# Perceiver block: WO's weight units in other raw slots, and attention's turns regrouped

## What was changed

The first four units of WO no longer go to slots 0 to 3, but to the four slots whose units are freed first (2 to 5); the loop of loads starts one ring later. In the list of attention the value blocks stand after key unit 1 of a batch (batch 1 has a second one after key unit 4; one stands after value unit 1 of sequence 3). In front of the block stands `turn_o`; `turn_weights` follows it before key unit 2; `turn_block` moves from value unit 1 to value unit 2, where `turn_new_weights` stands. The late product of new values of batch 7 moves from key unit 3 to key unit 1. ScalarE's copies and VectorE's row scale follow.

```diff
-            if u == (4 if what == "keys" else 2) and extra:
+            if u in extra:
                 yield "block", None, next(blocks)
 
-    units = list(stretch("keys", 0, False))
+    units = list(stretch("keys", 0, ()))
     for s in range(B):
         if s + 1 < B:
-            units += stretch("keys", s + 1, s < 6)
-        units += stretch("values", s, s in (1, 3))
+            units += stretch("keys", s + 1, (1, 4) if s == 0 else (1,) if s < 6 else ())
+        units += stretch("values", s, (1,) if s == 3 else ())
...
-HALVES = {("keys", 7, 3): 0, ("keys", 7, 5): 1, ...
+HALVES = {("keys", 7, 1): 0, ("keys", 7, 5): 1, ...
...
+WO_SLOTS = tuple(k % SLOTS for k in range(U_WO - SLOTS, U_WO - SLOTS + RING))
...
         if k < U_WO:
             slot = k % SLOTS
+        elif k < U_WO + RING:
+            slot = WO_SLOTS[k - U_WO]
         else:
             slot = k % RING
...
-            for k in range(RING):
+            for k in range(2 * RING):
                 load(U_WO + k, w_d[W_WO + k])
-            with sp.Fori(0, (U_FFN + NE * PER_EXPERT - U_WO) // RING - 1) as i:
+            with sp.Fori(0, (U_FFN + NE * PER_EXPERT - U_WO) // RING - 2) as i:
...
 # TensorE
-                turned_blocks = 0
+                turned_blocks, turn_after = 0, None
                 for n, (what, b, u) in enumerate(ATTENTION):
                     k = U_KEYS0 + n
+                    if what == "keys" and u == 1 and b > 1:
+                        turn_after = b - 2
                     if what == "block":
+                        if turn_after is not None:
+                            turn_o(turn_after)
+                            turn_after = None
+                        if ATTENTION[n - 1][:2] == ("keys", 1) and turned_blocks < blocks_before(n):
+                            turn_block(turned_blocks, 0)
+                            turned_blocks += 1
                         value_block(u, k)
...
-                        if u == 2 and s > 0:
-                            turn_o(s - 1)
-                        if u == 3 and s >= 0:
+                        if u == 2 and turn_after is not None:
+                            turn_o(turn_after)
+                            turn_after = None
+                        if u == 2 and s >= 0:
                             if turned_blocks:
                                 pe.wait_ge(new_v_copied, turned_blocks)
                             turn_weights(s)
...
-                        if u in (1, 6) and turned_blocks < blocks_before(n):
+                        if u in (2, 6) and turned_blocks < blocks_before(n):
                             turn_block(turned_blocks, s)
```

More of the change, by code:

```diff
@@ L65 @@
 LATE = 6
-HALVES = {("keys", 7, 3): 0, ("keys", 7, 5): 1, ("values", 6, 0): 2, ("values", 6, 2): 3, ("values", 6, 6): 4,
+HALVES = {("keys", 7, 1): 0, ("keys", 7, 5): 1, ("values", 6, 0): 2, ("values", 6, 2): 3, ("values", 6, 6): 4,
           ("values", 7, 1): 5}
@@ L148, in released @@
     return table
+WO_SLOTS = tuple(k % SLOTS for k in range(U_WO - SLOTS, U_WO - SLOTS + RING))
+assert all(EARLY_RING <= slot < RING + MORE_RAW for slot in WO_SLOTS)
 def landing_slots():
@@ L500, in _ @@
                     load_block(U_KEYS0 + n, u)
-            for k in range(RING):
+            for k in range(2 * RING):
                 load(U_WO + k, w_d[W_WO + k])
-            with sp.Fori(0, (U_FFN + NE * PER_EXPERT - U_WO) // RING - 1) as i:
+            with sp.Fori(0, (U_FFN + NE * PER_EXPERT - U_WO) // RING - 2) as i:
                 for k in range(RING):
-                    load(U_WO + RING + k, w_d[4 * i + (W_WO + RING + k)], RING, i)
+                    load(U_WO + 2 * RING + k, w_d[4 * i + (W_WO + 2 * RING + k)], RING, i)
             sp.wait_ge(meta_ready, 1)
@@ L764, in attention @@
                         split(U_KEYS0 + n + AHEAD)
+                    if what == "keys" and u == 2 and b > 1:
+                        turned_copy(b - 2)
                     if n > 0 and ATTENTION[n - 1][0] == "block":
@@ L777, in attention @@
                             score_rows(b, u // 2)
-                        if u == 1 and s > 0:
-                            turned_copy(s - 1)
                         if u == 6:
```

## The program it belongs to

```python
q = jnp.einsum('bsd,ed->bse', x, wq)
k = jnp.concatenate([k_cache, jnp.einsum('bsd,ed->bse', x, wk)], axis=1)
v = jnp.concatenate([v_cache, jnp.einsum('bsd,ed->bse', x, wv)], axis=1)
attn = jax.nn.softmax(jnp.einsum('bqd,bkd->bqk', q, k) * scale, axis=-1)
out = jnp.einsum('bqk,bkd->bqd', attn, v)
return jnp.einsum('bsd,ed->bse', out, wo)      # k_cache = v_cache = ctx_2048
```

## Baseline

| | before |
|---|---|
| time, median of 3 | 1222.78 us (1222.7 to 1223.43) |
| the profiled execution, its own time / its span | 1223.02 us / 1221.1 us |
| TensorE busy | 1188.1 us, 97% of the span |
| VectorE / ScalarE / GpSimd busy | 573.7 / 434.1 / 88.5 us |
| chain that ended last | TensorE 93%, VectorE 4%, ScalarE 1%, DMA 1% |
| moved by DMA | 268.78 MB, mean 220 GB/s |

### Its profile

One profiled execution on the slowest core, in us unless ns is written; L12 is line 12 of the kernel. 1 busy time (PEld: TensorE's weight loads), 2 busy tenths in 40 slices (PEclk: granted clock), 3 DMA queues, 4 the chain that ended last, 5 costly groups with the idle time before them and its releaser, 6 DMA issues.

```text
span 1221.1 us, 19274 instructions
## 1 busy us (share of the span) xinstructions
PE 1188.1 (97%) x7992; PEld 951.7 (78%) x7992; DVE 573.7 (47%) x882; ACT 434.1 (36%) x476; POOL 88.5 (7%) x66
## 2 busy tenths in 40 slices
PE   7999999999997999999998999999999999999996
PEld 7876454454454888888877999999898989999895
DVE  6322111101113565455556665646474756556465
ACT  3111323322223231134522545454544444454431
POOL 0000000000000000000001111121212111011202
PEclk9999999999998999999998999999999999999998
DMA  9424999999986342222334577677686666676742
GB/s 363 175 94 165 386 398 391 413 405 397 403 340 273 144 172 74 100 70 87 126 127 135 183 222 209 214 212 242 170 261 202 210 210 209 217 210 218 204 140 34
DMA packets 45078, 268.78 MB, mean 220 GB/s; under 512 B 5624, under 2 KB 5768, under 8 KB 16736
## 3 DMA queue, kind: packets, MB, share of 16 engines
q1 hardware_dynamic: 35616, 241.39, 53.7%
q0 software_dynamic: 9408, 26.62, 9.1%
HBM read 253.82 MB, written 14.16 MB: 219 GB/s over the span
## 4 chain that ended last, share of the span: by engine, by line
PE 93%; DVE 4%; ACT 1%; DMA 1%; issue 0%; POOLq 0%; SPq 0%; ACTq 0%; DVEq 0%
PE ps L1425 24%; PE ps L1427 23%; PE ps L1426 23%; PE ps L1668 8%; PE ps L1542 7%; DVE lo L942 1%; PE ps L1923 1%; DMA raw<-weights 1%; ACT hi L651 1%; DVE stats L946 1%; PE ps L1495 1%; PE ps L1765 1%; PE ps L1749 1%; PE ps L1439 1%; PE ps L1626 1%; PE ps L1564 0%
## 5 line engine op out<-in xcount | busy, mean ns | idle before, releaser
L1425 PE MATMUL ps<-act_hi,hi 128*128 128x240 f32 (+2 forms) x720 | 219.2, 304 | 2.9 <-DVE act_lo L968 2.2
L1427 PE MATMUL ps<-act_hi,lo 128*128 128x240 f32 (+2 forms) x720 | 218.9, 304 | 0.0
L942 DVE TENSOR_TENSOR lo<-raw,hi 128x2048 fp32r<-128x2048 f32 (+1 forms) x67 | 149.1, 2227 | 97.6 <-ACT hi L651 96.8
L942 DVE TENSOR_TENSOR lo_late<-raw,hi_late 128x2048 fp32r<-128x2048 f32 x58 | 132.9, 2292 | 124.5 <-ACT hi_late L651 123.6
L651 ACT ACTIVATE hi<-raw 128x2048 fp32r<-128x2048 f32 (+1 forms) x67 | 124.3, 1859 | 97.1 <-PE ps L1427 83.4
L1425 PEld LDWEIGHTS ps<-act_hi,hi 128*128 128x128 f32 x720 | 135.9, 189 | 19.4 <-issue 10.2
L651 ACT ACTIVATE hi_late<-raw 128x2048 fp32r<-128x2048 f32 x58 | 111.3, 1920 | 92.3 <-PE ps L1427 87.7
L1425 PE MATMUL ps<-act_hi,hi_late 128*128 128x240 f32 x512 | 142.4, 278 | 0.5 <-DVE h_lo L1388 0.2
L1427 PEld LDWEIGHTS ps<-act_hi,lo 128*128 128x128 f32 x720 | 136.2, 189 | 7.0
L1426 PE MATMUL ps<-act_hi,hi 128*128 128x240 f32 x512 | 141.2, 276 | 0.0
L1427 PE MATMUL ps<-act_hi,lo_late 128*128 128x240 f32 x512 | 140.5, 274 | 0.0
(11 more groups left out here) (254 smaller groups left out, 1966.7 us busy)
## 6 DMA issues: line engine op xcount, KB each, us to landing
raw<-weights SPq DMA_DIRECT2D x121, 1024.0 KB
raw<-keys SPq DMA_DIRECT2D x22, 1024.0 KB
raw<-context SPq DMA_DIRECT2D x19, 1024.0 KB
raw_more<-context SPq DMA_DIRECT2D x17, 1024.0 KB, 9.1
raw_more<-keys SPq DMA_DIRECT2D x15, 1024.0 KB, 8.8
raw_last<-context SPq DMA_DIRECT2D x12, 1024.0 KB, 12.6
raw_last<-keys SPq DMA_DIRECT2D x11, 1024.0 KB, 8.7
xq<-x_in SPq DMA_DIRECT2D x4, 512.0 KB, 6.6
```

Source lines behind the costliest of these rows:

```text
L942: dve.tensor_tensor(part(lo, k, kind), part(raw, k, kind), part(hi, k, kind), ALU.subtract).then_inc(lo_done, 1)
L1425: pe.matmul(out, a_hi, b_hi, start=first, stop=False)
L1427: return pe.matmul(out, a_lo, b_hi, start=False, stop=last)
```

## On the chip

The kernel needs nearly the same time, 0.42% less.

| | before | after |
|---|---|---|
| time, median of 6 runs each | 1223.75 us (1222.7 to 1224.92) | 1218.34 us (1217.2 to 1220.69) |
| ratio, 95% interval | | 0.9958 (0.9946 to 0.9971) |
| span of the profiled execution | 1221.1 us | 1215.3 us |
| first multiply on WO starts at | 384.63 us | 380.23 us |
| from there to the end of the span | 836.5 us | 835.1 us |

The kernel is 0.42% faster, about 5.4 us, a third of what was forecast. Of the 5.8 us between the spans 4.4 us lie ahead of the first WO multiply.

The account below looks back on a forecast made before the run. TensorE was taken to bound the kernel inside attention, and the transfer of the first WO unit at its end. 1222.8 - 10.7 (WO loads) - 5 (groups) gave about 1207 us, range 1203 to 1213.

Parts of the forecast that it names:

- WO's loads, 10.7 us: End of attention: WO loads queue straight behind the last values, splits done about with the last value unit; gain about 10.7 us.
- a slow stretch worth 2.0 us: Behind the wait for WO: granted clock 0.85 over 13.27 us, said to cost another 2.0 us.
- Groups, 0.75 us a batch: Inside attention: three breaks less at 0.25 us each, in some seven batches; 5 us, all on TensorE's path.
- The part of a break that was forecast to stay: Inside a group: the change of shape at the 64-row turns of weights keeps part of a break's 0.3 to 0.5 us.
- the units that have landed ahead cover 5 us: Inside attention: transfers are near their rate, but units landed ahead of use cover the 5 us TensorE gains.
- the transfers' share of 0.74: Last 47 us of attention: busy share 0.74, taken as room for the WO loads behind the last values.
- The way to a slower kernel: Earlier block finds its split not done; seven groups wait 2.3 us each, 16 us, WO gives nothing: 1239 us; slower 0.02.

## Review

### Why the prediction was wrong

The forecast was 1207 us (1203 to 1213), as 1222.8 - 10.7 - 5; measured were 1218.34 us against 1223.75 us.

**WO's loads, 10.7 us: right by itself but for 0.8 us.** The step said that in slots freed earlier the WO units would land and be split about when attention ends, which takes away a wait of 9.2 us and a slow stretch worth 2.0 us. The wait was taken 0.8 us too long: at 375.4 us TensorE was not through, the last unit of values ran until 376.22 us, and it idled 8.4 us. With 8.4 us the step's sum is 9.9 us. With the slots of WO alone the kernel took 1213.67 us, 9.9 us less (6.6 to 11.0 us by the interval); the wait was gone and the granted clock behind it was 1.00. In the full change the span shrank by 5.8 us in all: the first WO unit landed at 375.85 us instead of 371.55 us, TensorE still waited 2.1 us, and the slow stretch stayed in part (granted clock 0.89 over 13 us).

**Groups, 0.75 us a batch: right on TensorE, nothing in the end.** The step said that three breaks less in TensorE's stream of matmuls save 0.75 us in each batch, 5 us in all. With 19 MB of key loads left out, a batch took 30.88 us against 31.54 us before: 0.66 us where 0.75 us were forecast. The part of a break that was forecast to stay did stay: inside a group the first two turns of weights still take 0.36 us, where twelve more take 0.75 us. The Trainium skill's page "TensorEngine Tiling (Array Packing)", section Key Properties, says that a change of tiling mode drains the engine. The 0.36 us agree with that; no run here separates the drain from what else a turn's start costs. But the regrouping alone, with all loads, took 1225.33 us, ratio 1.0012 (1.0003 to 1.0022): no gain.

**The step that failed: "the units that have landed ahead cover 5 us".** The step said that a TensorE faster by 5 us would still find its keys and values landed. The forecast read the transfers' share of 0.74 in the last 47 us of attention as room for WO, and their lead as cover for a faster TensorE. Both were the same room, counted twice, and the regrouping also spent part of it: in the full change the share in that stretch is 1.01. The main cause of the small gain is that the transfers set the end of attention once WO is loaded straight behind the values: from 150 us on they run at a share of 1.02 and 399 GB/s, and little of what they miss earlier is made up. And they miss more than before: with two value blocks in batch 1 (each half a megabyte of weights, for 128 columns of the new values), the first behind its second key unit, TensorE works 11 us on one megabyte while all slots are full, and the share from 130 to 150 us falls from 0.98 to 0.82. By 150 us 2.2 MB less have been moved than with WO's slots alone, and the WO unit lands 4.3 us later, when as many megabytes have been moved (122 to 123). With the first two blocks of attention put back near their old places, one among the values of sequence 1 again, and all other groups kept, the share there was 0.95, the unit landed at 372.63 us and the kernel took 1214.04 us, ratio 0.9919 (0.9903 to 0.9935), where the full change beside it took 1216.65 us, ratio 0.9955 (0.9939 to 0.9970).

**The sum.** Two gains were added that belong to two chains, of which the later one counts. With WO's slots alone TensorE is through with attention at 375.83 us and the WO unit is split at 375.78 us: a tie. Five microseconds less on TensorE's chain do not show until the transfers' chain gets shorter as well; with 19 MB less to load both did, and WO started at 371.39 us (one run). Of the 15.7 us that were forecast, the 5 us of the groups did not show, 4.5 us of WO's 9.9 us were lost again to the idle transfers, and 0.8 us were never there: 5.4 us are left.

**The way to a slower kernel** that was named, blocks whose split comes too late in all seven groups at 2.3 us each, came in a mild form: twice TensorE waited 1.0 us behind ScalarE's copy of a block, and because the block landed late (ScalarE had stood 9.29 and 8.95 us waiting for it), not because ScalarE or VectorE were slow.

The Trainium skill's page "DMA: Bandwidth & Descriptors", section Where 436 GB/s comes from, states a ceiling of 435 GB/s for SBUF's ports, and that between HBM and SBUF the HBM side binds at about 358 GB/s. The measurement decides for the first: the kernel before moved 426 GB/s from 130 to 135 us, and the kernel after 399 GB/s with a share of 1.02 over 220 us, short rows of the tails included, which is within a tenth of that ceiling.

### What to carry to other kernels

Where an engine and the transfers are both near 100% in a stretch, write the end of each as a chain of its own and take the later; do not add their gains. Count a lead of landed units once. Work that needs few bytes, put where the slots are already full, makes the transfers idle, and that time comes back wherever something waits for a transfer: here in waits for keys from 222 us on, and most plainly at WO, 230 us later. Before such work is moved up, ask whether the transfers can spare the time: with the first two blocks standing later the kernel was 2.6 us faster than the full change beside it.

### What was not expected of the hardware

A lead of transfers is lost without any wait near the place: TensorE was busy 20.00 of 20 us from 130 to 150 us before and after the change, and the missing megabytes (16.9 moved from 60 to 150 us instead of 19.0) showed as waits only from 222 us on. And a wait for a transfer need not name one: 2.0 us of TensorE's waits are put down to ScalarE's copy of the attended rows, which stood behind the copy of a block that had not landed.
